# Eight expert tiles inside the last attention batch, weights loaded earlier, and the down projection's bias on VectorE

## The diff under test

Eight tiles, not two, get slots inside the last batch's chain, and the first five stores too. The first list is made at slot 262, not 278, and so ahead of the sixth quad's places. The expert weights w1 and w2 come in two halves, each as soon as the two oldest rings of attention operands that lie in the same memory are free; the two biases lie in a tile of their own. The down projection no longer begins with a product that adds b2; VectorE adds score x b2 to the residual row beforehand. Results of odd tiles go to bank 1, and the transposes use bank 0 alone. VectorE reads a tile's expert number one tile ahead.

```diff
-LISTED = FULL_QUADS + 2
+LISTED = FULL_QUADS + 1
+EARLY = 8
-COUNT_FULL, LIST_FULL = 258, 278
-READY_AT, TURN_AT, GELU_AT = (306, 308), (310, 322), (311, 331)
+COUNT_FULL, LIST_FULL = 258, 262
+READY_AT = (283, 285, 290, 294, 300, 306, 310, 314)
+TURN_AT = (284, 288, 293, 297, 302, 306, 311, 315)
+GELU_AT = (285, 289, 294, 298, 303, 307, 312, 318)
+STORE_AT = (296, 302, 308, 312, 316)
...
+    def down_out(p):
+        return bank[1 if p else 4][:, 0:D]
...
         sp.wait_ge(tables_in, 16)
+        for ring in range(2):
+            sp.wait_ge(st3_mm, NH * (BATCH - 3 + ring))
+            if ring:
+                sp.wait_ge(max_in[0], 16 * (BATCH // 2))
+            some = slice(E1 // 2 * ring, E1 // 2 * (ring + 1))
+            for n, name in enumerate(("w1", "w2")):
+                sp.dma_start(w_all[:, some, I1 * n:I1 * n + I1], t[name][:, some]).then_inc(tables_in, 16)
         sp.wait_ge(st3_mm, NH * (BATCH - 1))
-        for n, (name, width) in enumerate((("w1", I1), ("w2", I1), ("b1", I1 // P))):
...
+        sp.dma_start(biases5[:, :, 0:I1 // P], t["b1"]).then_inc(tables_in, 16)
+        sp.dma_start(biases5[:, :, I1 // P:I1 // P + D], t["b2"].partition_broadcast(P)).then_inc(tables_in, 16)
...
@@ GpSimd, in the loop over slots
+            if slot3 in STORE_AT:
+                store(STORE_AT.index(slot3), STORE_AT.index(slot3))
...
@@ VectorE, a tile
+                nc.vector.scalar_tensor_tensor(out=xr[:, p, 0:D], in0=biases5[:, bass.ds(e, 1), I1 // P:I1 // P + D].rearrange("p a w -> p (a w)"),
+                                               scalar=xr[:, p, D:D + 1], in1=xr[:, p, 0:D], op0=ALU.mult, op1=ALU.add).then_inc(biased5, 1)
...
-                e = dve.value_load(tile_expert[0:1, bass.ds(j, 1)], min_val=0, max_val=E1 - 1)
-                nc.vector.tensor_copy(w_own[:, p % 4], w_all[:, bass.ds(e, 1), :].rearrange("p a w -> p (a w)")).then_inc(own_done, 1)
+                nc.vector.tensor_copy(w_own[:, p % 4, W_MAIN:W_OWN], biases5[:, bass.ds(e, 1), 0:I1 // P].rearrange("p a w -> p (a w)"))
+                nc.vector.tensor_copy(w_own[:, p % 4, 0:W_MAIN], w_all[:, bass.ds(e, 1)].rearrange("p a w -> p (a w)")).then_inc(own_done, 1)
+                if p < XR - 1 and alive(j + 1, TILES):
+                    load_owner(j + 1, p + 1)
...
-        tile_step(2, 2)
         tile_list(bank[7][:, 0:E1], oh.rearrange("p a t e -> p (a t e)"), XR, TILES)
-        pipelined(dve, tile_step, TILES, 3, XR, XR, XR - 1, begin=3)
+        pipelined(dve, tile_step, TILES, 3, XR, XR, XR - 1, begin=EARLY)
...
@@ TensorE, a tile
-                nc.tensor.matmul(bank[4 + q2][:, 0:D], from_first[:], w_own[:, q, 2 * I1 + I1 // P:W_ALL], start=True, stop=False)
                 pe.wait_ge(gelu_done, c + 1)
                 for f in range(I1 // P):
-                    last = nc.tensor.matmul(bank[4 + q2][:, 0:D], gj[:, q2, f, :], w_own[:, q, I1 + D * f:I1 + D * f + D],
-                                            start=False, stop=(f == I1 // P - 1))
+                    last = nc.tensor.matmul(down_out(q2), gj[:, q2, f, :], w_own[:, q, I1 + D * f:I1 + D * f + D],
+                                            start=(f == 0), stop=(f == I1 // P - 1))
```

More of the change, by code:

```diff
@@ L68 @@
 NO_TOKEN = 1 << 20
-W_ALL = 2 * I1 + I1 // P + D
+W_MAIN = 2 * I1
+W_OWN = W_MAIN + I1 // P
+EARLY = 8
 EXP_LAG = 25
@@ L230, in _build @@
     quad_sum = sb("quad_sum", [P, 3, E1])
-    from_first = sb("from_first", [P, P])
     back_row = sb("back_row", [P, E0, CT, 1], U32)
@@ L343, in _build @@
     used[0] = 0
-    w_all = carve([P, E1, W_ALL])
-    w_own = alibi[:].rearrange("p h t -> p (h t)")[:, 0:4 * W_ALL].rearrange("p (a w) -> p a w", a=4)
+    w_all = carve([P, E1, W_MAIN])
+    biases5 = carve([P, E1, I1 // P + D])
+    w_own = alibi[:].rearrange("p h t -> p (h t)")[:, 0:4 * W_OWN].rearrange("p (a w) -> p a w", a=4)
     xr = carve([P, XR, ROW])
@@ L439, in _build @@
     rows_in = sem("rows_in")
-    zeros_in = sem("zeros_in")
     max_split = sem("max_split")
@@ L490, in _build @@
     rj_done = sem("rj_done")
+    biased5 = sem("biased5")
     stored = [sem(f"stored{k}") for k in range(2)]
@@ L542, in _ @@
         sp.dma_start(zero_dram.rearrange("(p n) t -> p n t", p=P),
-                     empty_row[:, 0:SEQ // 2].bitcast(BF16).unsqueeze(1).to_broadcast([P, COMBOS * NH // P, SEQ])).then_inc(zeros_in, 16)
+                     empty_row[:, 0:SEQ // 2].bitcast(BF16).unsqueeze(1).to_broadcast([P, COMBOS * NH // P, SEQ])).then_inc(slope_in, 16)
         sp.wait_ge(slope_set, 2)
@@ L609, in zero_rows @@
                     sp.dma_start(dst[PARTS:KROWS:STEP, r], zero_dram.rearrange("(p h) t -> p h t", p=COMBOS)).then_inc(rows_in, 16)
-        sp.wait_ge(zeros_in, 16)
+        sp.wait_ge(slope_in, 32)
         sp.wait_ge(rows_set, 1)
@@ L641, in _ @@
         sp.wait_ge(tables_in, 16)
+        for ring in range(2):
[5 more added lines that the diff above has]
+                sp.dma_start(w_all[:, some, I1 * n:I1 * n + I1], t[name][:, some]).then_inc(tables_in, 16)
         sp.wait_ge(st3_mm, NH * (BATCH - 1))
-        for n, (name, width) in enumerate((("w1", I1), ("w2", I1), ("b1", I1 // P))):
-            at = (0, I1, 2 * I1)[n]
-            sp.dma_start(w_all[:, :, at:at + width], t[name]).then_inc(tables_in, 16)
-        sp.dma_start(w_all[:, :, 2 * I1 + I1 // P:W_ALL], t["b2"].partition_broadcast(P)).then_inc(tables_in, 16)
+        sp.dma_start(biases5[:, :, 0:I1 // P], t["b1"]).then_inc(tables_in, 16)
+        sp.dma_start(biases5[:, :, I1 // P:I1 // P + D], t["b2"].partition_broadcast(P)).then_inc(tables_in, 16)
         def sorted_rows(j, p):
@@ L700, in _ @@
         pool.wait_ge(empty_set, 1)
-        nc.gpsimd.memset(from_first[:], 0.0).then_inc(const_zero, 1)
-        pool.wait_ge(const_zero, 5)
-        nc.gpsimd.memset(from_first[0:1], 1.0)
         nc.gpsimd.memset(empty_row[:, D:D + 1], float(NO_TOKEN))
@@ L754, in bias_strips @@
         def bias_strips():
-            pool.wait_ge(slope_in, 16)
+            pool.wait_ge(slope_in, 32)
             strip(nc.gpsimd.iota(rel, pattern=[[1, SEQ + P]], base=-P, channel_multiplier=-1, allow_small_or_imprecise_dtypes=True))
@@ L886, in add5, with store @@
             nc.gpsimd.tensor_tensor(before_b[:], before_b[:], quad_sum[:, 2], ALU.add).then_inc(quad5, 1)
+        def store(j, p):
+            wait_apart(pool, (rj_done, j + 1))
+            nc.gpsimd.indirect_dma_start(out=out_rows, out_offset=bass.IndirectOffsetOnAxis(ap=xr[:, p, D + 1:D + 2].bitcast(U32), axis=0),
+                                         in_=rj[:, p % 2, :], in_offset=None, bounds_check=T - 1,
+                                         oob_is_err=False).then_inc(stored[p % 2], 16)
         for slot3 in range(FIRST_SLOT, LAST_SLOT):
@@ L904, in _ @@
                     send_sorted(q, k)
[L906 to L913, removed]
+            if slot3 in STORE_AT:
+                store(STORE_AT.index(slot3), STORE_AT.index(slot3))
+        pipelined(pool, store, TILES, 0, XR, XR, XR - 1, begin=len(STORE_AT))
     chain = [0]
@@ L1381, in tile_list, with load_owner @@
             dve.wait_ge(slots5_done, QUADS + 2 if lo else LISTED)
+        owners = {}
+        def load_owner(j, p):
+            owners[p] = dve.value_load(tile_expert[0:1, bass.ds(j, 1)], min_val=0, max_val=E1 - 1)
         def tile_step(j, p):
             if alive(j, TILES):
+                if isinstance(j, int) and j == 0:
+                    dve.wait_ge(tables_in, 112)
+                if p == 0:
+                    load_owner(j, 0)
+                e = owners.pop(p)
                 dve.wait_ge(xr_in[p], 16 // XR * (j - p) + 16)
@@ L1389, in tile_step @@
                                         ALU.mult, ALU.add).then_inc(hj_done, 1)
+                nc.vector.scalar_tensor_tensor(out=xr[:, p, 0:D], in0=biases5[:, bass.ds(e, 1), I1 // P:I1 // P + D].rearrange("p a w -> p (a w)"),
+                                               scalar=xr[:, p, D:D + 1], in1=xr[:, p, 0:D], op0=ALU.mult, op1=ALU.add).then_inc(biased5, 1)
                 if alive(j - 4, TILES):
                     dve.wait_ge(down5_mm, j - 3)
-                if isinstance(j, int) and j == 0:
-                    dve.wait_ge(tables_in, 80)
-                e = dve.value_load(tile_expert[0:1, bass.ds(j, 1)], min_val=0, max_val=E1 - 1)
-                nc.vector.tensor_copy(w_own[:, p % 4], w_all[:, bass.ds(e, 1), :].rearrange("p a w -> p (a w)")).then_inc(own_done, 1)
+                nc.vector.tensor_copy(w_own[:, p % 4, W_MAIN:W_OWN], biases5[:, bass.ds(e, 1), 0:I1 // P].rearrange("p a w -> p (a w)"))
+                nc.vector.tensor_copy(w_own[:, p % 4, 0:W_MAIN], w_all[:, bass.ds(e, 1)].rearrange("p a w -> p (a w)")).then_inc(own_done, 1)
+                if p < XR - 1 and alive(j + 1, TILES):
+                    load_owner(j + 1, p + 1)
             c, q2, r = j - 3, (p + 1) % 2, (p - 3) % XR
@@ L1400, in tile_step @@
                     dve.wait_ge(stored[q2], 8 * (c - q2))
```

(22 more changed lines are left out.)

## The computation

```python
logits = (x @ w_red) @ wg_n.T
gates = softmax(logits); idx = argmax(gates); scores = gates[idx]
h = gelu(einsum('td,edf->etf', x, w1) + b1[:, None, :])
y = einsum('etf,efd->etd', h, w2) + b2[:, None, :]
out = y[idx] * scores             # E, D, F = 8, 128, 512
x = x + out                       # block input: layernorm(x)
```

## The kernel as it stood

| | |
|---|---|
| time before, median of 3 | 815.08 us (814.79 to 819.62) |
| profiled execution | 820.6 us, span 818.8 us |
| mean granted clock of TensorE | 0.955 |
| busy, whole span | PE 92%, DVE 61%, POOL 54%, ACT 50% |
| stretch 680 to 700 | PE 17.27 of 20 us, clock 0.95, DMA share 0.72 |
| stretch 700 to 720 | PE 13.07 of 20 us, clock 0.67, DMA share 0.21 |
| stretch 720 to 740 | PE 18.28 of 20 us, clock 0.78 |
| stretch 740 to 800 | PE 60.00 of 60 us, clock 1.00 |

### Its profile

One profiled execution on the slowest core, in us unless ns is written; L12 is line 12 of the kernel. 1 busy time (PEld: TensorE's weight loads), 2 busy tenths in 40 slices (PEclk: granted clock), 3 DMA queues, 4 the chain that ended last, 5 costly groups with the idle time before them and its releaser, 6 DMA issues.

```text
span 818.8 us, 17921 instructions
## 1 busy us (share of the span) xinstructions
PE 755.9 (92%) x5345; PEld 534.6 (65%) x5345; DVE 496.6 (61%) x1825; ACT 413.0 (50%) x1023; POOL 444.2 (54%) x741
## 2 busy tenths in 40 slices
PE   4798999999989999997889999999999999689994
PEld 3787945666667778645365566666666654489994
DVE  3898455333223232333778888988989883566661
ACT  2566222222223232224338777777778777446662
POOL 5411404777573434243437666878787665556653
PEclk9899589999999999999999999999999999779998
DMA  9999999111201332331534433433333304412220
GB/s 252 228 235 190 199 199 204 53 52 53 59 18 62 89 121 84 94 109 42 148 117 118 118 110 94 119 104 114 119 116 100 96 16 171 110 40 60 57 60 12
DMA packets 103629, 88.90 MB, mean 109 GB/s; under 512 B 8269, under 2 KB 93856, under 8 KB 101196
## 3 DMA queue, kind: packets, MB, share of 16 engines
q1 hardware_dynamic: 97132, 76.39, 39.2%
q0 software_dynamic: 5600, 11.16, 4.2%
q10 hardware_dynamic: 816, 0.39, 0.2%
HBM read 45.24 MB, written 42.25 MB: 107 GB/s over the span
## 4 chain that ended last, share of the span: by engine, by line
PE 76%; DVE 13%; issue 4%; POOL 2%; ACT 2%; DMA 1%; DVEq 0%; POOLq 0%; SPq 0%; ACTq 0%
PE bank L1810 10%; PE bank L1811 9%; PE bank L1994 7%; PE bank L1945 7%; PE bank L1973 6%; PE bank L1833 5%; PE bank L1862 4%; PE bank L2079 4%; PE bank L2093 4%; DVE rt L1240 3%; PE bank L1976 2%; PE bank L1886 2%; PE bank L1784 2%; PE bank L2006 1%; PE bank L1917 1%
## 5 line engine op out<-in xcount | busy, mean ns | idle before, releaser
L1550 ACT ACTIVATE arena<-bank 128x512 f32<-128x512 f32 x256 | 151.5, 596 | 37.0 <-PE bank L1973 17.3
L1144 DVE TENSOR_TENSOR arena<-arena,bank 128x320 f32<-128x320 f32 (+1 forms) x112 | 64.1, 572 | 158.3 <-ACT arena L1520 158.1
L1520 ACT ACTIVATE arena<-bank 128x320 f32<-128x320 f32 (+1 forms) x112 | 56.5, 506 | 170.1 <-PE bank L1811 170.1
L1240 DVE CUSTOM_DVE_ANT_0 rt<-bank,alibi 128x256 f32<-128x256 f32 x288 | 109.3, 420 | 16.1 <-PE bank L1945 13.2
L1973 PE MATMUL bank<-arena 105*128 105x256 bf16 x512 | 103.7, 275 | 3.1 <-ACT arena L1550 2.8
L1945 PE MATMUL bank<-arena 96*128 96x256 bf16 (+1 forms) x512 | 99.6, 276 | 6.1 <-DVE arena L1240 4.5
L1810 PE MATMUL bank<-arena 128*128 128x320 f32 (+1 forms) x224 | 98.3, 521 | 2.4 <-DVE arena L1144 2.4
L861 POOL TENSOR_TENSOR arena<-arena 128x234 f32<-128x234 f32 (+2 forms) x192 | 83.8, 470 | 20.4 <-ACT arena L1550 20.3
L1811 PE MATMUL bank<-arena 128*128 128x320 f32 (+1 forms) x224 | 94.4, 503 | 0.0
L737 POOL DMA_INDIRECT xg_rows<-arena,slot x64 | 61.8, 966 | 52.2 <-DVE slot L1102 33.0
L1235 DVE TENSOR_REDUCE arena<-bank 128x2 f32<-128x512 f32 x112 | 76.3, 688 | 15.7 <-PE bank L1945 14.9
(11 more groups left out here) (292 smaller groups left out, 1461.1 us busy)
## 6 DMA issues: line engine op xcount, KB each, us to landing
sorted_rows<-empty_row SPq DMA_DIRECT2D x1, 16896.0 KB, 108.7
arena<-qk_parts SPq DMA_DIRECT2D x60, 192.0 KB
qk_parts<-arena SPq DMA_DIRECT2D x16, 384.0 KB, 2.8
back_rows<-empty_row SPq DMA_DIRECT2D x1, 4096.0 KB, 33.9
arena<-back_rows SPq DMA_DIRECT2D x16, 256.0 KB, 2.7
arena<-in_w SPq DMA_DIRECT2D x2, 2048.0 KB, 11.3
arena<-qk_parts SPq DMA_DIRECT2D x30, 128.0 KB
xg_rows<-empty_row SPq DMA_DIRECT2D x1, 2600.0 KB, 22.5
```

The lines of the kernel that those rows point to most:

```text
L1144: nc.vector.tensor_tensor(out, sil[:, k, 0:out.shape[1]], bank[4 + k][:, 0:out.shape[1]], ALU.mult).then_inc(hid_done, 1)
L1240: last = nc.vector.tensor_tensor_reduce(biased[n % 2 * QT + u], bank[n % 2][:, SEQ * u:SEQ * u + SEQ], alibi[:, h, P * (1 - u):P * (1 - u) ...
L1550: nc.scalar.activation(prT3[:, n % PR].rearrange("p k t -> p (k t)"), bank[2 + n % 2][:], ACT.Exp).then_inc(exp3_done, 1)
```

## Forecast, written ahead of the run

The prediction took TensorE to set the pace at the kernel's end, with up projections 2.12 us apart. Its terms, 10.6 + 3.7 - 5 = 9.3 us saved, gave 805.8, stated as 806.0 us, range 797 to 814.

## On the chip

Slower: a run takes 0.88% more time than it did.

The changed kernel took 826.30 us against 818.05 us, medians of 20 runs each; the ratio is 1.0088, 95% interval 1.0071 to 1.0106. The profiled execution took 829.15 us, its span 827.4 us; it is the slowest of the 20, which begin at 818.89 us, and no trace of a faster one was kept.

What follows compares the result with a forecast made beforehand.

Steps and rivals of the forecast that it cites:

- five tiles taken out of the loop: Tile loop at the kernel's end: tiles 3 to 7 leave it for the last batch's chain, saving 5 x 2.12 = 10.6 us.
- a shorter tile: Tile loop: with the bias off TensorE, the period falls to 2.0 us, saving 31 x 0.12 = 3.7 us.
- 5 us given back: Around the last batch's chain: 4 us waiting for the last quad's scattered rows, plus 1 us net for chain delays.
- gelu and exponential alternate: Inside the last batch's chain on ScalarE: two table loads of 1.28 us, partly hidden, within 1 us net.
- 1 us net for chain delay: Last batch's chain: table loads and six more tiles ahead of its steps on in-order engines cost 1 us net.
- The wait for the last scattered rows: Second list's first tile waits for the last quad's scattered rows and its own read, formerly covered by tiles 3 to 7: 4 us.
- The period of 2.0 us a tile: Tile loop: up projections 2.12 us apart would come every 2.0 us, not 1.9, without the bias product on TensorE.
- The work of VectorE, which the forecast feared: Tile loop: VectorE's second row pass and small copy hold the period at 2.0 us; in the slower case, 2.12 us.
- TensorE's clock: Last batch's chain: a busier TensorE may lose less clock; in the slower case early tiles run at half clock.
- The way to a slower kernel that the forecast named: Early tiles at half clock take some 4 us each, delaying the chain 15 us; VectorE keeps the loop at 2.12 us: 819 us.

## Looking back

### Why the prediction was wrong

The forecast was 806 us, 1.1% faster, with a range of 797 to 814 that did not hold the time; the kernel became 0.9% slower. It was a sum of 10.6 us for five tiles taken out of the loop, 3.7 us for a shorter tile, and 5 us given back.

**The main cause was not in the sum: ScalarE reloads its function tables in every round of the tile loop.** With no tile left ahead of that loop, it begins with the exponential's table in place, and each round of four tiles then loads a table for the copy at its head and gelu's table for the gelu behind it, 1,283 ns each, 14 loads in seven rounds. TensorE waits for the late gelu, and a round takes about 9.4 us where four tiles at 1.90 us would take 7.6. One gelu of a single column ahead of the loop removed the loads; the kernel went from 1.0088 to 0.9993 of the time before, 7.8 us, more than the whole loss of 0.9%. The kernel before with one exponential put at the same place, and none of the change, became slower by 1.2%. The forecast saw gelu and exponential alternate, but priced the loads inside the last batch's chain only.

The Trainium skill, in "ScalarE: Activation LUTs", section "What ACT_TABLE_LOAD costs", gives 1,283 ns for a load and a drain of about 1,380 ns with it. The trace agrees on the load; of a drain it shows nothing, as the gelu before ends at 749.58, the load starts at 749.59 and the copy 1.30 us later (750.89). The Trainium skill, in "ScalarE activation tables: per-element evaluation and per-set limits", section "Table sets in the compiler and the runtime", says that the compiler's back end places the table loads per block. The trace fits this, with loads at the head of each round and none in the three other tiles.

**Five tiles out of the loop, 10.6 us: this step failed too.** It counted the whole loop time of five tiles as saved. But the kernel before already did all of its first eight tiles between the last group of attention's exponentials and tile 8, the first tile of the second list. Moving six of them forward brought tile 8 no earlier: it started 38.4 us after these exponentials, against 37.5 us before, and TensorE was busy for 22.6 of the 40 us from 700 to 740, against 31.4. The last quad's first scatter came 9.4 us later in that count, where the forecast allowed 1 us net for chain delay. With two early tiles and all stores behind the chain, all else of the change kept and gelu's table in place, the scatter was back within 0.2 us of the kernel before and the time was 0.9937. With eight early tiles and gelu's table in place it was 0.9993, so the early tiles with their stores cost 4.6 us, where the forecast had 10.6 - 5 = 5.6 us of gain.

In the trace, work of the early tiles stood ahead of steps of the last batch's chain on the same engine. The first half of the last normalisation came 6.0 us later after these exponentials (18.53 us, before 12.56), the second half 8.5 us later (21.64, before 13.12), as two gelus stood between them, and the router's result 9.2 us later (25.08, before 15.87). ScalarE loaded a table four times up to the last quad's first scatter (705.27, 710.59, 712.29, 726.07), where the forecast had two loads and the kernel before had one. From 714.88 to that scatter the chain of waits lies on GpSimd, with four early stores in it (714.88, 721.14, 726.23, 727.53), about 1.3 us each. Tiles and stores were not tried apart, so their shares of the 9.4 us stay open.

**The wait for the last scattered rows, 4 us: about right in size.** From the first of these scatters to the transpose of the first tile behind the list it took 9.7 us (729.47 to 739.14), before 6.0 (719.49 to 725.52), so 3.6 us more.

**The period of 2.0 us a tile: wrong as the kernel stood, right once the table loads are away.** In the changed kernel it was 70.50 / 30 = 2.35 us, so the 3.7 us of gain became 6.9 us of loss. The kernel with gelu's table set ahead had 2.04 us, that with two early tiles 58.88 / 30 = 1.96. The work of VectorE, which the forecast feared, was not the limit: its five operations of a tile start 0.26, 0.26, 0.26 and 0.07 us apart and the last takes 0.69 us, 1.54 us together. Above 1.90 lie its waits for the landing of the stores, 6.8 us in 50 with the loads away, its register load at every eighth tile, 2.0 us in the same 50, and the slow first tile; how much each adds was not separated.

**TensorE's clock: half right.** From 700 to 720 the granted clock rose from 0.67 to 0.96, with TensorE busy for 16.39 of the 20 us against 13.07. Then it idled 9.57 us for tile 8's rows, the clock over 720 to 740 was 0.72, and the next eight up products, tile 7's, took 1.80 us, at the lower of the two levels (1.2 and 2.4 GHz), against 0.89 later. The way to a slower kernel that the forecast named, early tiles at half clock with a loop at 2.12 us, did not occur: the early up projections in the chain of waits took 0.89 and 0.91 us, the full level.

In the traces the forecast missed by 9.3 + 8.6 = 17.9 us. The loop is 6.9 + 3.7 = 10.6 of it, and the stretch from the last exponentials to tile 8 is 5.6 + 0.9 = 6.5.

### What to carry to other kernels

Look at which function table ScalarE holds where a loop begins: moving the first tiles out of a loop's prologue can put two table loads into every round, and one tiny activation ahead of the loop takes them out again. Work put into the gaps of a chain is free only where nothing of the chain queues behind it on the same engine; measure from a fixed event of the chain to the first item that comes after it, and compare that with what the kernel before had done by then. When a wait is removed, ask which wait is next: here each of the list, the scatter and the store stood close behind another.

### What was not expected of the hardware

A table load costs little where it finds slack: of the 2.57 us of two loads, 1.2 us a round reached the end in the kernel before, and 1.3 us in the changed one (70.50 - 61.08 = 9.4 us over seven rounds). VectorE's operations on 128 x 128 elements are shown with about 0.34 us each, but back to back they start 0.26 us apart, so the added pass over the row and the copy of four columns cost 0.33 us a tile together.
